# One graph layer with experts on one core: the order of VectorE's work in the edge pass, and where x1 joins the output

## What was changed

In the edge pass VectorE's order within a quarter changes: the addition (`accumulate`) comes ahead of the weighting, the one-hot columns of the next batch ahead of the fourth reduction, and the rescaling (`fade_first`) behind the first reduction. `node_out` is set to zero by one transfer during linear attention, and the seven transfers that filled it with x1 at the gate are gone, with the waits for them. x1 is added by the experts: of the two blocks that hold a node's row, the one of its first choice adds it. For this VectorE makes `own_part` = row weight * b2 + chosen * x1, and one operation joins it to the product out of PSUM (`finish`); ScalarE's `out_copy` and VectorE's `add_bias` are gone. The normalised row goes to a tile of its own.

```diff
                     if old and q % 2 == 0:
                         tiles = node_tiles(dve, k, n - 2, q // 2)
-                    if old:
-                        weigh(n - 2, q, s2)
                     if q == 0 and older:
                         accumulate(n - 3, 6, before[2])
                     if q > 0 and old:
                         accumulate(n - 2, 2 * (q - 1), (first if q == 2 else tiles)[(2 * (q - 1)) % 4])
+                    if old:
+                        weigh(n - 2, q, s2)
                     if new and q == 1:
                         one_hot(n, 1)
                     for b in range(2):
...
                     if met and q == 0:
                         add_sources(n - 1, s1, turn if j > 0 else turn - 1)
-                    if q == 0 and old:
-                        fade_first(n - 2, tiles[0])
-                        first = tiles
                     if met and q == 0:
                         leak(n - 1, s1)
...
+                    if new and q == 3 and not (isinstance(n, int) and n == NBATCH - 1):
+                        one_hot(n + 1, 0)
                     if new:
                         reduce(n, q, s)
-                    if new and q == 3 and not (isinstance(n, int) and n == NBATCH - 1):
-                        one_hot(n + 1, 0)
+                    if q == 0 and old:
+                        fade_first(n - 2, tiles[0])
+                        first = tiles
...
-            sp.dma_start(k.node_out[NPAD + 1:NPAD + P + 1, :], zeros[:, 0:C]).then_inc(cleared, 16)
+            sp.dma_start(k.node_out[1:NPAD + P + 1, :].rearrange("(t p) c -> p t c", p=P),
+                         zeros[:, 0:C].unsqueeze(1).to_broadcast([P, NT + 1, C])).then_inc(cleared, 16)
...
-            pool.wait_ge(x1_ready, CHUNKS)
-            for c in range(CHUNKS):
-                pool.dma_start(k.node_out[c * G * P + 1:(c + 1) * G * P + 1, :].rearrange("(t p) c -> p t c", p=P),
-                               k.acc[:, c * G:(c + 1) * G, 0:C]).then_inc(filled[c], 16)
...
-                if g >= GROUPS // 2:
-                    for c in range(CHUNKS):
-                        if c * G * ROW // 512 == g - GROUPS // 2:
-                            act.wait_ge(filled[c], 16)
...
-                    out_copy(act, s, i - 1, n)
...
-                nc.vector.tensor_scalar(rows[s][:, 0:C], rows[s][:, 0:C], rows[s][:, C + 4:C + 5], rows[s][:, C + 5:C + 6],
+                nc.vector.tensor_scalar(rows_n[s][:, :], rows[s][:, 0:C], rows[s][:, C + 4:C + 5], rows[s][:, C + 5:C + 6],
...
+            def own_rows(i, s, e):
+
+                dve.wait_ge(tag_step, 2 * i + 2)
+                nc.vector.tensor_scalar(own_part[s % 2][:, :], k.b2_rows[:, bass.ds(e * C, C)], row_weight[s][:, 0:1], None, ALU.mult).then_inc(own_step, 1)
+                dve.wait_ge(own_step, i + 1)
+                nc.vector.scalar_tensor_tensor(own_part[s % 2][:, :], rows[s][:, 0:C], chosen[s][:, 0:1], own_part[s % 2][:, :],
+                                               ALU.mult, ALU.add).then_inc(tags_read, 1)
...
+            def finish(i, s, n):
+                dve.wait_ge(y_done, i + 1)
+                dve.wait_ge(tags_read, i + 1)
+                if n is not None:
+                    dve.wait_ge(out_sent[s], n * 16)
+                nc.vector.scalar_tensor_tensor(out[s][:, :], ps_y[s % 2][:, 0:C], row_weight[s][:, 0:1], own_part[s % 2][:, :],
+                                               ALU.mult, ALU.add).then_inc(y_copied, 1)
...
                     read_tags(i, (1 + s) % 4, None if first and s < 3 else turn - 1)
+                    own_rows(i, (1 + s) % 4, e)
                     relu_second((1 + s) % 2, i, e)
                     if ahead > s:
                         normalize(i + 2, (3 + s) % 4, it + (1 + (3 + s) // 4))
-                    add_bias(i - 1, s, expert_of(dve, i - 1))
+                    finish(i - 1, s, None if first else it)
```

More of the change, by code:

```diff
@@ L1517, in gate @@
         placed, tags_out = sem("g_placed"), sem("g_tags_out")
-        filled = [sem(f"filled{c}") for c in range(NT // G)]
         row_hot_ready = [sem("row_hot_pool"), sem("row_hot_dve")]
@@ L1870, in experts @@
         out = [sb(f"e_out{s}", [P, C]) for s in range(4)]
+        rows_n = [sb(f"e_rows_n{s}", [P, C]) for s in range(4)]
+        own_part = [sb(f"own_part{s}", [P, C]) for s in range(2)]
+        chosen = [sb(f"chosen_first{s}", [P, 1]) for s in range(4)]
         row_weight = [sb(f"row_weight{s}", [P, 1]) for s in range(4)]
@@ L1880, in experts @@
         w1_half = [sem("w1_half_a"), sem("w1_half_d")]
-        ht_a, ht_d, y_done, y_copied, biased = sem("ht_a"), sem("ht_d"), sem("y_done"), sem("y_copied"), sem("e_biased")
+        ht_a, ht_d, y_done, y_copied, own_step = sem("ht_a"), sem("ht_d"), sem("y_done"), sem("y_copied"), sem("own_step")
         pool_seen, tag_step, tags_read = sem("e_pool_seen"), sem("tag_step"), sem("tags_read")
@@ L1917, in add_rows @@
             def add_rows(i, s, before):
-                pool.wait_ge(biased, i + 1)
+                pool.wait_ge(y_copied, i + 3)
                 if before is not None:
@@ L1945, in turn @@
             for a in range(2):
-                last = nc.tensor.transpose(ps_x[s % 2][:, a * P:(a + 1) * P], rows[s][:, a * P:(a + 1) * P], k.ident[:, :])
+                last = nc.tensor.transpose(ps_x[s % 2][:, a * P:(a + 1) * P], rows_n[s][:, a * P:(a + 1) * P], k.ident[:, :])
             last.then_inc(turned, 1)
@@ L1992, in rows_copy @@
             nc.scalar.copy(rows_t[s][:, :], ps_x[s][:, 0:C]).then_inc(xt_ready, 1)
[L1994 to L2000, removed]
         def relu_first(act, s, i, e):
@@ L2022, in _, with turn_of_four @@
             relu_first(act, 0, 0, e)
-            def turn_of_four(it, n):
+            def turn_of_four(it):
                 for s in range(4):
@@ L2031, in turn_of_four @@
                     relu_first(act, (1 + s) % 2, i, e)
-                    out_copy(act, s, i - 1, n)
[L2034 to L2037, removed]
+            with act.Fori(0, fours) as it:
+                turn_of_four(it)
             copy_out(act, 1)
@@ L2051, in read_tags @@
                     dve.wait_ge(out_sent[s], n * 16)
-                nc.vector.tensor_scalar(row_weight[s][:, :], tag[:, 1:2], k.expert_col[:, bass.ds(i, 1)], tag[:, 3:4],
-                                        ALU.is_equal, ALU.mult).then_inc(tag_step, 1)
+                nc.vector.tensor_scalar(chosen[s][:, :], tag[:, 1:2], k.expert_col[:, bass.ds(i, 1)], None, ALU.is_equal).then_inc(tag_step, 1)
                 nc.vector.tensor_copy(node_row[s][:, :], k.to_row[:, bass.ds(i, 1)])
-                dve.wait_ge(tag_step, i + 1)
-                nc.vector.tensor_tensor(row_weight[s][:, :], row_weight[s][:, :], tag[:, 2:3], ALU.add).then_inc(tags_read, 1)
+                dve.wait_ge(tag_step, 2 * i + 1)
+                nc.vector.scalar_tensor_tensor(row_weight[s][:, :], chosen[s][:, :], tag[:, 3:4], tag[:, 2:3], ALU.mult, ALU.add).then_inc(tag_step, 1)
+            def own_rows(i, s, e):
[4 more added lines that the diff above has]
+                                               ALU.mult, ALU.add).then_inc(tags_read, 1)
             def relu_second(s, i, e):
@@ L2093, in _ @@
             read_tags(0, 0, None)
+            own_rows(0, 0, e)
             relu_second(0, 0, e)
@@ L2099, in _ @@
             turn_of_four(fours - 1, False, 3)
-            add_bias(blocks - 1, 0, expert_of(dve, blocks - 1))
+            finish(blocks - 1, 0, fours)
 def program(nc, k):
```

## What the kernel has to compute

```python
edge_index = jnp.stack([src, dst])                  # 100000 edges, 6250 nodes, dst sorted
xn = _layernorm(x)                                  # 6250 x 256
x = x + gnn(xn, edge_attr_3, edge_index) + mix(xn)  # this sum is called x1 below
x = x + ffn(_layernorm(x))
...
def gnn(x, ...):                                    # H = 8 heads, D = 32
    h = (x @ W.T).reshape(n, H, D)
    h_src, h_dst = h[src], h[dst]
    alpha = einsum(h_src, a_src) + einsum(h_dst, a_dst)
    enc = relu(edge_attr @ edge_W.T + edge_b).reshape(-1, H, D)
    alpha = leaky(alpha + sum(enc * h_dst, axis=-1), 0.2)
    ex = exp(alpha - segment_max(alpha, dst)[dst])
    attn = ex / segment_sum(ex, dst)[dst]
    return segment_sum(h_src * attn[..., None], dst) + bias
def ffn(x, ...):                                    # 8 experts, top 2 by the gate, hidden 1024
    for e in range(8):
        y = relu(x @ W1[e].T + b1[e]) @ W2[e].T + b2[e]
        out = out + combine[..., e:e + 1] * y
```

## Where the time went without the edit

| | us |
|---|---|
| median of 3 executions | 2485.59 |
| lowest, highest | 2485.48, 2487.38 |
| the profiled execution's own time | 2493.2 |
| its span in the trace | 2491.5 |
| busy PE | 2150.1 (86%) |
| busy DVE | 1776.1 (71%) |
| busy ACT | 1310.3 (53%) |
| busy POOL | 1248.2 (50%) |

### Profiler output for the unedited kernel

How to read it: one execution, slowest core, us unless ns; L and a number is a source line. 1 busy time by engine, 2 the same in 40 slices (tenths; PEclk the granted TensorE clock), 3 DMA queues, 4 the chain that set the end, 5 groups by cost and what they waited for, 6 DMA issues and landing times. The chain is left out here.

```text
span 2491.5 us, 57348 instructions
## 1 busy us (share of the span) xinstructions
PE 2150.1 (86%) x12949; PEld 1710.4 (69%) x12950; DVE 1776.1 (71%) x3745; ACT 1310.3 (53%) x3517; POOL 1248.2 (50%) x1418
## 2 busy tenths in 40 slices
PE   0597768999899989998998997878999999999993
PEld 0465436666666666666666665478999999999993
DVE  5788968999899989998998997773444444444441
ACT  0365536777677767776776775543343343433331
POOL 4121037777777767776777671153333433334331
PEclk9798889999999999999999998889999999999997
DMA  8233067777777767776778772961222222222224
GB/s 236 74 141 100 3 221 226 227 226 228 213 225 225 221 199 219 227 221 198 217 227 243 215 221 65 318 203 33 38 36 37 36 36 38 35 37 36 36 38 116
DMA packets 231253, 367.22 MB, mean 147 GB/s; under 512 B 48189, under 2 KB 177595, under 8 KB 230639
## 3 DMA queue, kind: packets, MB, share of 16 engines
q0 software_dynamic: 64912, 161.90, 26.5%
q1 hardware_dynamic: 158323, 193.65, 24.9%
q10 hardware_dynamic: 7788, 9.19, 1.3%
HBM read 311.05 MB, written 61.96 MB: 150 GB/s over the span
## 5 line engine op out<-in xcount | busy, mean ns | idle before, releaser
L755 POOL DMA_INDIRECT rows<-h_rows,row_idx x880 | 835.1, 949 | 313.1 <-issue 278.1
L928 PE MATMUL ps_sum<-weighted,onehot_f 128*128 128x264 f32 x1760 | 446.3, 397 | 0.3
L1958 PE MATMUL e_ps_ht<-e_rows_t,w_now 128*128 128x128 f32 x3360 | 394.9, 276 | 0.0
L913 PE MATMUL ps_hd<-hd,onehot 128*128 128x264 bf16 x2640 | 378.0, 280 | 13.0 <-DMA hd<-hd_part_rows 6.4
L1958 PEld LDWEIGHTS e_ps_ht<-e_rows_t,w_now 128*128 128x128 f32 x3360 | 386.1, 193 | 0.1
L928 PEld LDWEIGHTS ps_sum<-weighted,onehot_f 128*128 128x128 f32 x1760 | 319.7, 192 | 91.6 <-ACT arena L830 43.2
L1967 PE MATMUL e_ps_y<-arena,hidden_t 128*128 x1680 | 379.8, 379 | 0.0
L1922 POOL DMA_INDIRECT node_out<-e_out,node_row x105 | 168.8, 1607 | 392.2 <-DVE e_out L2071 375.5
L780 ACT ACTIVATE enc<-ps_enc 128x512 f32<-128x512 f32 x440 | 261.1, 593 | 182.6 <-PE ps_enc L900 179.4
L1967 PEld LDWEIGHTS e_ps_y<-arena,hidden_t 128*128 128x128 f32 x1680 | 311.3, 190 | 38.0
L1017 DVE TENSOR_TENSOR prod<-enc,ps_hd 128x528 f32<-128x528 f32 x440 | 289.4, 697 | 24.7 <-PE ps_hd L913 22.1
(11 more groups left out here) (368 smaller groups left out, 2877.9 us busy)
## 6 DMA issues: line engine op xcount, KB each, us to landing
hd<-hd_part_rows SPq DMA_DIRECT2D x440, 198.0 KB
loc_row<-local_rows SPq DMA_DIRECT2D x110, 256.0 KB
w_raw<-in_W SPq DMA_DIRECT2D x16, 1024.0 KB
rows<-h_rows,row_idx POOLq DMA_INDIRECT x880
hd_part_rows<-h_parts SPq DMA_DIRECT2D x49, 198.0 KB, 2.0
h_rows<-h_row SPq DMA_DIRECT2D x49, 136.0 KB, 1.7
base_rows<-base_ring SPq DMA_DIRECT2D x49, 128.0 KB, 1.7
g_base<-base_rows SPq DMA_DIRECT2D x7, 896.0 KB
```

The costliest lines, as they stand in the source:

```text
L755: pool.indirect_dma_start(rows[s][:, v, :], None, k.h_rows[:, :], bass.IndirectOffsetOnAxis(ap=src_idx[s][:, v:v + 1], axis=0)).then_inc(r ...
L913: last = nc.tensor.matmul(ps_hd[:, 2 * (p % 2) + v, 0:ROW], onehot[half][:, c:c + P], hd[p % 4][:, i * ROW:(i + 1) * ROW], start=i == 0, s ...
L928: last = nc.tensor.matmul(ps_sum[p % 2][:, 0:ROW], onehot_f[:, b, :], weighted[:, b, :], start=v == 0, stop=v == 1 and p % 2 == 0)
L1958: last = nc.tensor.matmul(ps_ht[n][:, m * P:(m + 1) * P], w1[s][:, 2 * a + n, m * P:(m + 1) * P], rows_t[s][:, a * P:(a + 1) * P], start=a ...
```

## On the chip

The kernel now needs 1.8% less time.

The changed kernel takes 2443.09 us (median of 4 executions, 2439.31 to 2443.8) where the kernel before takes 2486.43 us: a ratio of 0.9823, 95% interval 0.9806 to 0.984, or 43.3 us by the medians. The forecast was 2450 us (2425 to 2475).

A forecast was written before the change was run, and what follows sets the result against it. It took the edge pass as a ring of VectorE and TensorE waiting for each other, with GpSimd's gathers close behind as floor; 2485.6 - 30 - 6 + 2 - 0.5 = about 2451, said as 2450 us, range 2425 to 2475.

The forecast's parts named there:

- Edge pass, 30 us forecast: Edge pass: the new order removes no work and gains 31.5 us and little more, about 30 us because of the gathers.
- the wait at the rescaling, 31.5 us: Edge pass: VectorE stops once a batch at the rescaling for ScalarE's store of the last sum, 31.5 us in 51 batches.
- the weighting's 10.2 us: Edge pass: the weighting waits 10.2 us for the turned exponents, partly filled by the addition placed ahead of it.
- The forecast's 21.2 us a batch: Edge pass: batches before the change take about 21.2 us, against 20.2 us a batch for the gathers.
- How the stall goes: Edge pass: addition first, TensorE's join runs under the weighting, its store comes sooner, and the later rescaling finds it done.
- The join's 62.3 us of waiting for the addition: Edge pass: TensorE's join, on which ScalarE's store hangs, waits for VectorE's addition, 62.3 us over the pass.
- The floor: Edge pass: 880 gathers take 835.1 us plus 278.1 us of issue, 1113 us over 55 batches, 20.2 us each, limiting the gain.
- The way to the other side: Edge pass: the addition, now first, delays each weighting and collect, 0.3 us in 220 quarters; about 2510 us; slower 0.07.
- Gate, 6 us forecast: Gate: 6.4 MB of writes leave; of waits of 10.9 us (raw weights) and 7.8 us (ScalarE's exponential), 6 us come back.
- The 2 us for zeros meeting the base rows: Linear attention: the same bytes go out as zeros where transfers are sparse; collision with the base rows costs 2 us.
- Experts: Experts: stay bound by TensorE, with no idle time ahead of its second product; VectorE's extra operation fits beneath it.
- The tail behind the last product: Tail: one operation shorter, gaining about half a microsecond.

## Looking back

### Why the prediction was right in its sum, and where it was wrong

The main cause: VectorE limits the edge pass before and after, and it lost two waits in each batch, one at the rescaling, and half of one at the start of the batch, ahead of the weighting. In the 47 steady batches (those that hold no turn of a loop and do not lie at an end) its idle time fell from 1.08 to 0.34 us a batch, its busy time stayed at 19.6 us, and the median batch fell from 20.65 to 20.04 us. The new order of the edge pass alone took the kernel from 2487.7 to 2448.6 us (ratio 0.9843), 39 of the 43 us; x1 added by the experts alone is worth 0.27%.

**Edge pass, 30 us forecast, 39 measured.** The steady batches gave 33.4 us in the traces, close to what was counted, but from other terms. The forecast took the wait at the rescaling, 31.5 us, and let the addition fill a part of the weighting's 10.2 us. In the 47 steady batches the rescaling's wait was 28.3 us and went whole; 12.7 us lay ahead of the weighting at the start of a batch, of which 6.3 us stay, now ahead of the addition; and VectorE's operations took 1.4 us longer. That the totals agree is in part luck. What the sum had no term for are the four batches at crossings: three turns of the loop of 12 batches, and the end of SyncE's loop. There the two traces differ by another 11.4 us (113.1 to 101.7 us for four batches), of which some 4 us are noise: with x1 added by the experts and the old order of the edge pass these four took 109.4 us. The forecast's 21.2 us a batch is the mean of all 54 distances, in which the crossings lay hidden: steady batches took 20.65 us, crossings 27 to 29.

**How the stall goes: wrong step.** The forecast said that with the addition ahead of the weighting the join runs under the weighting, so the store comes sooner and the rescaling finds it done. With the rescaling put back to its old place and the addition still first, the stall stayed, 31.1 us in 47 waits. TensorE was still in its fetch when the addition ended, 1.5 us ahead of the join in the trace, and in TensorE's order this join also stands behind `meet_fades`, which waits for the same weighting (its weight load was held 30 times, 9.2 us). So the join cannot run under the weighting, and the store was as late as ever. It is the rescaling's own move behind a reduction of 1.24 us that covers the stall: with that move kept and the weighting first again, the rescaling waited 3.4 us in the whole pass. The join's 62.3 us of waiting for the addition were no lever: in that same kernel 49.5 us of them returned, and its ratio of 0.9849 lies 0.0026 above the whole change's, within the noise.

**What the addition's move does give.** The weighting no longer starts a batch by waiting for the turned exponents: 14.2 us over the edge pass before, 0.5 after. The crossings are also shorter in the kernels that add first (101.4 to 105.3 us in sum) than in those that weigh first (108.0 to 113.1). The moves' gains do not add up. The median steady batch is 20.65 us with neither, 20.32 with the addition's (and the one-hot's), 20.06 with the rescaling's (and the one-hot's), 20.04 with all three; VectorE's idle time in it is 1.08, 0.77, 0.51 and 0.34 us.

**The floor: near in size, wrong as the reason.** The forecast held the gain to about 30 us because the gathers set a floor of 20.2 us a batch (1113 us over 55 batches). After the change they do run almost without a pause: 837.9 us and 268.3 us of idle time between them, 1.257 us from start to start or 20.1 us a batch, beside a median batch of 20.04. But VectorE does not wait for their rows: it did so in the first two batches, 5.2 us together, and never in a steady one. What the gathers cost it is time within its operations. In 31 of the 47 steady batches (20.03 to 20.07 us) the two one-hot operations took 1.18 us and the addition of the gathered source parts 0.33; in 10 others, with the same 16 gathers, they took 0.96 and 0.28, and the batch took 19.77 us. VectorE was idle 0.34 us in both. With two gathers fewer in each batch nearly all batches were of the short kind (median 19.77 us), with the same 0.34 us idle, and the kernel fell to 0.976 of the time before. So VectorE is the limit after the change too, and 0.27 us of its usual batch come from operations that run longer beside a gather.

**The way to the other side did not come.** The forecast feared that the addition, now first, would wait 0.3 us in each of 220 quarters. In the steady batches VectorE was idle 0.13 us ahead of it, once a batch (6.3 us in 47). The price named for this, about 2510 us, does not follow from its terms either: 66 us on 2451 are 2517, and about 2547 if the rescaling's wait only moves.

**Gate, 6 us forecast, 6.6 in the traces.** The wait of 10.9 us for raw weights behind the copies of x1 fell to 1.6 us, and ScalarE's exponential then held VectorE 0.3 us instead of 7.8. This went as forecast. The 2 us for zeros meeting the base rows did not show: VectorE waited 2.1 us for those writes, 2.0 before, and the edge pass started no later.

**Experts: right.** VectorE is busier by 87 us over the kernel (1776.1 to 1863.5), and TensorE's second product still has no idle time ahead of it. The tail behind the last product went from 37.4 to 36.7 us, where half a microsecond was forecast.

What stays open: why the crossings are shorter. TensorE's longest idle time there is "issue" (a wait that the profile does not name) in both kernels, 5.4 to 6.2 us before and 3.6 to 4.4 us after at three crossings, and no run takes it apart.

### What to carry to other kernels

In a loop that one engine limits, an operation that waits each turn for a neighbour is moved behind work that is ready and longer than the wait; what the other engines wait for is not worth counting while they have slack. Before adding gains together, take a clean length of a turn without loop crossings, and the limiting engine's idle time in it (here 1.08 us of 20.68): a change of order alone can give no more than that. Two engines that keep the same pace need not wait for each other: look for the wait itself (here 5.2 us in the whole pass), and if there is none, compare the lengths of the same operation in short and long turns. A bulk copy that only has to be there later is best taken out of the stretch where other loads are waited for.

### What the runs showed of the hardware

VectorE's one-hot operation (bf16 to bf16, 1024 columns) took 0.48 us or 0.70 us, by where it fell against a gather. Two such operations after the change, with the gathers around them by the timeline:

```profile
809.07 0.95 POOL L755 DMA_INDIRECT rows<-h_rows,row_idx  x1 [0.30 <-issue]
...
809.57 0.69 DVE L1008 TENSOR_SCALAR onehot<-loc_row,iota_col 128x1024 bf16<-128x1024 bf16 x1
...
817.85 0.95 POOL L755 DMA_INDIRECT rows<-h_rows,row_idx  x1 [0.30 <-issue]
...
817.93 0.48 DVE L1008 TENSOR_SCALAR onehot<-loc_row,iota_col 128x1024 bf16<-128x1024 bf16 x1
```

Started 0.50 us into a gather it took 0.69 us, started 0.08 us into one 0.48 us. The two fell into step: between 600 and 900 us most batches show the same two offsets, about 0.5 and 0.1 us, and the same two durations. In three places of the pass it was the gather that was longer, as here:

```profile
749.63 1.07 POOL L755 DMA_INDIRECT rows<-h_rows,row_idx  x1 [0.30 <-issue]
...
750.11 0.48 DVE L1008 TENSOR_SCALAR onehot<-loc_row,iota_col 128x1024 bf16<-128x1024 bf16 x1
```

In the kernel with 14 gathers the operation mostly fell 0.33 us into a gather and took 0.48 us there; between 400 and 1400 us its mean was 486 ns, against 560 after the change. The Trainium skill (SBUF — State Buffer, "SBUF: two separate sides") says that VectorE in its two-port modes and GpSimd share a pair of ports as an exclusive lock: whoever starts first holds it for the whole instruction. The trace agrees that the one delays the other, but not on the whole instruction: the operation that started 0.08 us into a gather ended, at its 0.48 us, while that gather was still running. No run here shows in which mode the operation runs, so that these ports are the reason is not shown.
